# Reordering the GCN stage of a two-layer graph and mixture-of-experts kernel: VectorE applies one norm before it adds the other graph's residual, and GpSimd and VectorE do three more pieces of work in another order

## The chip, the cores and the metric

The kernel runs on one NeuronCore of a Trainium2 chip. The metric is the device time of one execution in microseconds (us), given as the median of several executions. The core's engines run side by side and meet only at semaphores: TensorE (PE in the profile; its weight loads are PEld), VectorE (DVE), ScalarE (ACT), GpSimd (POOL) and SyncE (SP, which issues plain DMAs here). Each engine takes its instructions in the order in which its program lists them.

## The reference

The input is `x` (16 graphs, 512 nodes, 256 features) and a 512x512 adjacency for each graph. Four blocks follow one another, each with a layer norm ahead of it and a residual around it:

```python
x = x + gcn(_layernorm(x), adj, W1, b1, W2, b2, W3, b3)   # relu(adj@(x@W1)+b1), relu(adj@(.@W2)+b2), adj@(.@W3)+b3
x = x + moe8(_layernorm(x), Wr, br, W1, b1, W2, b2)       # softmax over 8 experts, top 2
x = x + attention(_layernorm(x), adj, Wp, bp, C)          # 8 heads, tanh(adj * scores)
x = x + moe64(_layernorm(x), gate_w, w1, w3, w2, ...)     # 64 experts, top 2, and a shared expert
```

The change touches only the first block. Its stage in the kernel also does the norm and the router of the second block: which two experts each token goes to, and at which row of which expert's buffer it is stored.

## The kernel before

The phases run one after the other: `gcn_phase`, `moe0_phase`, `attention_phase`, `moe1_phase`, `combine_phase`. `x` stays in SBUF throughout.

`gcn_phase` works on the 16 graphs in 8 couples. Couple q holds graphs 2q (h = 0) and 2q+1 (h = 1). Every engine has its own function `couple(q, first, last)`, an order written out by hand, and `couples` runs it for q = 0 to 7. All products are done in two parts (a high part that ScalarE rounds and copies out, and a low part that VectorE makes by subtraction, always at line 123), so each product is three matmuls.

The router of a graph trails its GCN by one couple: in couple q the engines do the GCN of couple q and the norm and routing of couple q-1. The names that matter, with the lines of the profile:

- TensorE, in this order: `mix(q,0)`, `mix(q,1)` (L387 to L389), `route_turn(q-1,0)` (transposes, L130), `layer_one` of both graphs, with `route_logits(q-1,0)` between (L462), `route_turn(q-1,1)`, `support` of both with `route_logits(q-1,1)` between (L413 to L418), `route_counts(q-1,0)` (L794, L796), `layer_two(q,0)`, `route_counts(q-1,1)`, `layer_two(q,1)`, `support` again, and `layer_out` of both graphs (L117 to L119).
- `mix(q,h)` waits until the low part of the adjacency is there (`adj_lo`, VectorE's `split_adj(q,h)`, two halves), and until the PSUM that it overwrites has been added to x: for `mix(q,1)` that is `residual_stats(q-1,1)`.
- `route_counts(q,h)` waits for `member_ready`, which VectorE raises at the end of `route_choose(q,h)` (L676 to L701).
- VectorE: `norm1_stats` and `norm1_apply` (the first norm of the next couple: L138, L143 and L157), `residual_stats` (adds the bias-corrected output to x at L649 and then takes the second norm's statistics, L138 and L143), `norm2_apply` (L157), `route_scores`, `route_choose`, `route_rows` (L708 to L718, which gives the rows to scatter to), and the low parts `split_mix`, `split_layer`, `split_support`, `split_x`, `split_adj`.
- GpSimd: `scale1` and `scale2` turn the variances into reciprocal standard deviations (L150, L152) for the first and second norm, `add_bias` adds the last layer's bias to x (L314), `scatter(q,h,k)` writes the token numbers (L328) and starts four indirect DMAs (L333), which store the tokens in the experts' buffers.
- ScalarE copies the high parts out of PSUM; for the layers it writes `a_feath` (L537) and `a_feat` (L539) for each half of the features.

`norm2_apply(q,h)` waits for `scale2(q,h)`; `scale2(q,h)` needs the statistics of `residual_stats(q,h)`; and GpSimd comes to it only after everything that stands before it in its program. `scatter(q,h,0)` waits for `route_rows(q,h)`.

Of the kernel before, what the change touches and what calls it, by code (L numbers as in the profile page):

```python
# [170 lines left out]
def gcn_phase(nc, a, m, sb):  # L171

    x, adj, ident = m["x"], m["adj"], m["ident"]
    with ExitStack() as ctx:
# [117 lines left out]
        @block.gpsimd  # L292
        def _(pool):
            pool.memset(m["half"][:], -0.5).then_inc(init_pool, 1)
            pool.memset(zeros[:, :, 0:D], 0.0).then_inc(init_pool, 1)
            pool.memset(zeros[:, :, D:DW], 1.0).then_inc(init_pool, 1)
            pool.memset(xn2[:, :, :, D:DW], 0.0).then_inc(init_pool, 1)
            pool.wait_ge(init_pool, 4)

            def scale1(q, h):  # L300
                g = 2 * q + h
                pool.wait_ge(ln1_step, 2 * g + 2)
                norm_scale(pool, mv1[:, h], m["half"], rs1[:, h], ln1_rs, 2 * g, mark_pool)

            def scale2(q, h):
                g = 2 * q + h
                pool.wait_ge(ln2_step, 2 * g + 2)
                norm_scale(pool, mv2[:, h], m["half"], rs2[:, h], ln2_rs, 2 * g, mark_pool)

            def add_bias(q, h):  # L310
                g = 2 * q + h
                pool.wait_ge(xn1_ready, g + 1)
                for t in range(T):
                    ins = pool.tensor_tensor(x[:, g * T + t, :], x[:, g * T + t, :], bias3[:], ALU.add)  # L314
                ins.then_inc(biased, 1)

            def scatter(q, h, k):

                g = 2 * q + h
                if k == 0:  # L320
                    pool.wait_ge(rows_ready, g + 1)
                else:
                    pool.wait_ge(scattered[h], 16 * (2 * T * q + T))
                own_wait(pool, mark_pool)
                at = 5 * q + 2 * k + h
                pool.wait_ge(token_step, 5 * q + 1)
                own_wait(pool, mark_pool)
                pool.tensor_scalar(xn2[:, h, :, D].bitcast(U32), token[:], float(k * TOK + h * N), None, ALU.add)\  # L328
                    .then_inc(token_step, 1)
                pool.wait_ge(token_step, at + 2)  # L330
                own_wait(pool, mark_pool)
                for t in range(T):
                    pool.indirect_dma_start(  # L333
                        out=m["moe0_in"], out_offset=bass.IndirectOffsetOnAxis(ap=rows[:, h, k, t:t + 1], axis=0),
                        in_=xn2[:, h, t, :], in_offset=None).then_inc(scattered[h], 16)

            def next_tokens(q):
                pool.wait_ge(token_step, 5 * q + 5)
                own_wait(pool, mark_pool)
                pool.tensor_scalar(token[:], token[:], float(2 * N), None, ALU.add).then_inc(token_step, 1)  # L340

            def couple(q, first, last):
                if not first:
                    scale2(q - 1, 0)
                add_bias(q, 0)
                if not first:
                    scale2(q - 1, 1)
                add_bias(q, 1)
                if not first:
                    scatter(q - 1, 0, 0)  # L350
                if not last:
                    scale1(q + 1, 0)
                    scale1(q + 1, 1)
                if not first:
                    scatter(q - 1, 1, 0)
                    scatter(q - 1, 0, 1)
                    scatter(q - 1, 1, 1)
                    next_tokens(q - 1)

            scale1(0, 0)  # L360
            scale1(0, 1)
            pool.wait_ge(s_w, 16 * 9)
            pool.tensor_copy(token[:], m["consts"][:, C_TOK:C_TOK + T]).then_inc(token_step, 1)
            couples(pool, NQ, couple)
            scale2(NQ - 1, 0)
            scale2(NQ - 1, 1)
            for k in range(2):
                for h in range(2):
                    scatter(NQ - 1, h, k)
            for h in range(2):  # L370
                pool.wait_ge(scattered[h], 16 * 2 * T * NQ)
# [226 lines left out]
        def _(dve):  # L598
# [44 lines left out]
            def residual_stats(q, h):  # L643
                g = 2 * q + h
                dve.wait_ge(biased, g + 1)
                for c in range(TB):
                    dve.wait_ge(out_done, TB * g + c + 1)
                    xc = x[:, bass.ds(g * T + 2 * c, 2), :]
                    dve.tensor_tensor(xc, xc, p_tok[h][:, 2 * c:2 * c + 2, :], ALU.add).then_inc(x1_ready, 1)  # L649
                dve.wait_ge(x1_ready, TB * g + TB)  # L650
                norm_stats(dve, x, g, st2[:, h], mv2[:, h], ln2_step, 2 * g, mark_dve)

            def norm2_apply(q, h):
                g = 2 * q + h
                dve.wait_ge(ln2_rs, 2 * g + 2)
                if not (isinstance(q, int) and q == 0):
                    dve.wait_ge(scattered[h], 16 * 2 * T * q)
                norm_apply(dve, x, g, mv2[:, h], rs2[:, h], xn2[:, h, :, 0:D], xn2_ready)
# [44 lines left out]
            def route_rows(q, h):  # L703

                g = 2 * q + h
                s = ROWS_STEPS * g
                dve.wait_ge(count_done, g + 1)
                dve.tensor_tensor(pos[:], count[:, 0:T, :], m["count0"][:].unsqueeze(1).broadcast_to([P, T, E0]),  # L708
                                  ALU.add).then_inc(rows_step, 1)
                dve.wait_ge(rows_step, s + 1)  # L710
                dve.tensor_tensor(m["count0"][:], m["count0"][:], count[:, T, :], ALU.add)
                dve.tensor_tensor(own[:], oh[:], pos[:].unsqueeze(1).broadcast_to([P, 2, T, E0]), ALU.mult)\
                   .then_inc(rows_step, 1)
                dve.wait_ge(rows_step, s + 2)
                dve.tensor_reduce(ownpos[:], own[:], AX, ALU.add).then_inc(rows_step, 1)
                dve.wait_ge(rows_step, s + 3)

                dve.scalar_tensor_tensor(out=rows[:, h], in0=idf[:], scalar=float(REGION), in1=ownpos[:],  # L718
                                         op0=ALU.mult, op1=ALU.add).then_inc(rows_ready, 1)

            def couple(q, first, last):
                if not first:
                    residual_stats(q - 1, 1)
                    split_adj(q, 1)
                    norm2_apply(q - 1, 0)
                split_mix(q, 0)
                if not first:
                    norm2_apply(q - 1, 1)
                split_mix(q, 1)
                split_layer(q, 0, one_feat, one_lo)  # L730
                if not first:
                    route_scores(q - 1, 0)
                split_layer(q, 1, one_feat, one_lo)
                split_support(q, 0, sup1_hi, sup1_lo)
                if not first:
                    route_choose(q - 1, 0)
                split_support(q, 1, sup1_hi, sup1_lo)
                if not first:
                    route_scores(q - 1, 1)
                    route_rows(q - 1, 0)  # L740
                    route_choose(q - 1, 1)
                split_layer(q, 0, two_feat, two_lo)
                if not last:
                    norm1_stats(q + 1, 0)
                if not first:
                    route_rows(q - 1, 1)
                if not last:
                    norm1_stats(q + 1, 1)
                split_layer(q, 1, two_feat, two_lo)
                if not last:  # L750
                    norm1_apply(q + 1, 0)
                split_support(q, 0, sup2_hi, sup2_lo)
                if not last:
                    split_x(q + 1, 0)
                    norm1_apply(q + 1, 1)
                split_support(q, 1, sup2_hi, sup2_lo)
                if not last:
                    split_x(q + 1, 1)
                residual_stats(q, 0)
                if not last:  # L760
                    split_adj(q + 1, 0)
# [17 lines left out]
            dve.wait_ge(w_split, 1)  # L779
            low_part(dve, wl[:], w[:], wh[:]).then_inc(w_split, 1)  # L780
            couples(dve, NQ, couple)
            residual_stats(NQ - 1, 1)
            norm2_apply(NQ - 1, 0)
            norm2_apply(NQ - 1, 1)
            for h in range(2):
                route_scores(NQ - 1, h)
# [1050 lines left out]
```

## Time and profile before

| | |
|---|---|
| median of 3 executions | 2629.91 us (2626.95 to 2634.7) |
| the profiled execution | 2634.7 us, its span in the trace 2632.6 us |
| PE busy over the span | 2124.5 us (81%) |
| DVE busy | 1672.1 us (64%) |
| ACT busy | 1201.1 us (46%) |
| POOL busy | 862.2 us (33%) |
| PE's first matmul | at 25.95 us of the span |
| the last matmul of the GCN itself | starts at 477.11 us |

The `gcn_phase` takes about the first fifth of the span. The busy time of PE is modelled from pipelined matmuls, so whether TensorE truly never waits is read from the distances between the starts of its instructions rather than from the busy share. In rows of the timeline the columns are: start (us), duration (us), engine, line, operation, output <- input, shapes, and in brackets the idle time ahead of it with the engine that ended it.

### The profile page before, as it was taken

The page shows a single profiled execution, that of the slowest core. Times are in us where ns is not written, and L with a number is a line of the kernel's source. Part 1 is how long each engine was busy: PE and PEld are TensorE (multiplying, and loading weights), DVE is VectorE, ACT ScalarE, POOL GpSimd, SP SyncE. Part 2 cuts the span into 40 slices and gives each one's busy share as a digit, 9 for nine tenths or more (in the row PEclk, how much of TensorE's full clock was granted, in tenths as well). Part 3 has the DMA queues.
Part 4 walks back from the last instruction along what each step waited for, and adds up shares of the span by engine and source line. Part 5 has one row for each costly group of instructions (what it writes and reads, how often), then busy time and mean ns, then how long its engine had stood idle before and what let it go on. Part 6 is the DMA issues. An engine that isn't in the chain of part 4 may idle for free. (4 is left out here: it accounts for less than half of the span.)

```text
span 2632.6 us, 40044 instructions
## 1 busy us (share of the span) xinstructions
PE 2124.5 (81%) x12480; PEld 1588.2 (60%) x12480; DVE 1672.1 (64%) x3583; ACT 1201.1 (46%) x1660; POOL 862.2 (33%) x965
## 2 busy tenths in 40 slices
PE   6999999459999999488888887788887588788840
PEld 5988888358888888244444444444444466666630
DVE  5787777336666666377767677777676355555537
ACT  3444444046666666144444444444444255555530
POOL 2456445413333333011111111222111255555540
PEclk9999999679999999689889899998899799999975
DMA  6345541155555554322111111111110244444429
GB/s 244 133 172 189 199 155 42 56 189 175 174 180 184 175 165 122 115 73 87 61 64 49 52 48 50 50 53 64 52 34 3 70 136 149 138 129 139 142 95 352
DMA packets 149602, 313.17 MB, mean 119 GB/s; under 512 B 37580, under 2 KB 85041, under 8 KB 145424
## 3 DMA queue, kind: packets, MB, share of 16 engines
q1 hardware_dynamic: 117264, 269.86, 30.7%
q0 software_dynamic: 32256, 42.40, 4.7%
q8 instruction: 30, 0.49, 0.1%
q14 instruction: 52, 0.43, 0.0%
HBM read 205.78 MB, written 152.64 MB: 136 GB/s over the span
## 5 line engine op out<-in xcount | busy, mean ns | idle before, releaser
L1358 ACT ACTIVATE c_att<-c_att 128x1024 f32<-128x1024 f32 x256 | 270.9, 1058 | 267.3 <-DVE c_att L1449 225.5
L1693 POOL DMA_INDIRECT moe_y<-d_y,d_goal x256 | 252.0, 984 | 226.6 <-ACT d_y L1664 148.6
L1449 DVE TENSOR_TENSOR c_att<-c_p_s,adj 128x1024 f32<-128x1024 f32 x256 | 299.4, 1220 | 32.2 <-PE c_p_s L1271 18.7
L866 POOL DMA_INDIRECT moe_y<-b_y,b_goal x160 | 171.1, 1069 | 366.2 <-DVE b_y L948 327.4
L117 PE MATMUL b_p_y<-b_w2h,b_hh 128*128 128x256 f32 x640 | 186.8, 292 | 6.8 <-DVE b_hl L123 6.8
L1280 PE MATMUL c_p_o<-c_att,c_xp 128*32 128x512 f32 x1024 | 164.1, 718 | 30.0 <-ACT c_att L1358 20.5
L1271 PEld LDWEIGHTS c_p_s<-c_xcth,c_xpth 32*128 32x128 f32 x512 | 44.8, 205 | 222.6 <-DVE c_att L1449 178.9
L118 PE MATMUL b_p_y<-b_w2l,b_hh 128*128 128x256 f32 x640 | 178.8, 279 | 0.0
L119 PE MATMUL b_p_y<-b_w2h,b_hl 128*128 128x256 f32 x640 | 178.5, 279 | 0.0
L1271 PE MATMUL c_p_s<-c_xcth,c_xpth 32*128 32x512 f32 x512 | 114.3, 564 | 77.5 <-DVE c_att L1449 68.8
L123 DVE TENSOR_TENSOR b_hl<-b_ht,b_hh 128x512 fp32r<-128x512 f32 x160 | 110.7, 692 | 103.8 <-ACT b_ht L1062 101.5
L333 POOL DMA_INDIRECT moe_in<-a_xn,a_rows x128 | 141.6, 1107 | 57.5 <-issue 36.1
L123 DVE TENSOR_TENSOR d_xl<-d_p_tr,d_xh 128x1024 fp32r<-128x1024 f32 x64 | 78.4, 1225 | 114.0 <-ACT d_xh L1654 109.2
L1219 POOL DMA_INDIRECT moe_in<-c_xn,c_rows x128 | 131.1, 1024 | 53.9 <-issue 39.4
L150 POOL TENSOR_SCALAR c_rs<-c_mv 128x4 f32<-128x4 f32 x32 | 7.1, 222 | 397.6 <-DVE c_mv L143 397.6
L117 PE MATMUL b_p_h<-b_xh,b_w1h 128*128 128x512 f32 x320 | 127.6, 399 | 3.6 <-DVE b_w1l L123 3.6
L117 PEld LDWEIGHTS b_p_y<-b_w2h,b_hh 128*128 128x128 f32 x640 | 120.3, 188 | 15.2 <-DVE b_hl L123 15.1
L118 PE MATMUL b_p_h<-b_xl,b_w1h 128*128 128x512 f32 x320 | 127.5, 398 | 0.0
L119 PE MATMUL b_p_h<-b_xh,b_w1l 128*128 128x512 f32 x320 | 127.4, 398 | 0.0
L1061 ACT ACTIVATE b_hh<-b_p_h,b_b 128x512 fp32r<-128x512 f32 x160 | 110.3, 689 | 29.0 <-PE b_p_h L119 12.2
L1676 ACT ACTIVATE d_hh<-d_ht 128x512 fp32r<-128x512 f32 x64 | 40.4, 631 | 180.9 <-DVE d_ht L1731 136.7
L130 PE MATMUL d_p_tr<-consts,d_xin 128*128 128x128 f32 x512 | 77.9, 301 | 55.4 <-DMA d_xin<-moe_in 38.4
(238 smaller groups left out, 6099.5 us busy)
## 6 DMA issues: line engine op xcount, KB each, us to landing
b_w<-in_moe_w SPq DMA_DIRECT2D x80, 512.0 KB, 5.2
moe_in<-a_zeros SPq DMA_DIRECT2D x65, 520.0 KB, 11.2
d_xin<-moe_in SPq DMA_DIRECT2D x64, 520.0 KB
adj<-in_adj SPq DMA_DIRECT2D x32, 1024.0 KB, 5.4
b_xin<-moe_in SPq DMA_DIRECT2D x40, 520.0 KB, 5.4
c_g<-moe_y SPq DMA_DIRECT2D x32, 512.0 KB
moe_y<-c_zeros SPq DMA_DIRECT2D x32, 512.0 KB, 7.1
d_w<-in_moe_w SPq DMA_DIRECT2D x64, 256.0 KB
```

The source lines that it names most:

```text
L117: pe.matmul(out, lh, rh, start=start, stop=False)
L118: pe.matmul(out, lh, rl, start=False, stop=False)
L119: return pe.matmul(out, ll, rh, start=False, stop=stop)
L123: return dve.tensor_tensor(low, whole, high.bitcast(F32), ALU.subtract)
L333: pool.indirect_dma_start(out=m["moe0_in"], out_offset=bass.IndirectOffsetOnAxis(ap=rows[:, h, k, t:t + 1], axis=0), in_=xn2[:, h, t, :], ...
L866: pool.indirect_dma_start(out=m["moe0_y"], out_offset=bass.IndirectOffsetOnAxis(ap=goal[:, h, t:t + 1], axis=0), in_=y[:, h, t, :], in_off ...
L1219: pool.indirect_dma_start(out=m["moe1_in"], out_offset=bass.IndirectOffsetOnAxis(ap=rows[:, h, k, t:t + 1], axis=0), in_=xn3[:, h, t, :], ...
L1271: mm = pe.matmul(p_s[:, i, :], left[r, f, tok], right[r, f, :], start=(n == 0), stop=(n == 2))
L1280: mm = pe.matmul(p_o[DH * i:DH * i + DH, f, :], xp[:, t, c:c + DH], att[:, u % 2, i, :], start=(t == 0), stop=(t == T - 1))
L1358: act.activation(part, part, ACT.Tanh).then_inc(att_ready, 1)
L1449: ins = dve.tensor_tensor(att[:, u % 2, 2 * i:2 * i + 2, :], p_s[:, 2 * i:2 * i + 2, :], adj[:, h, t, :].unsqueeze(1).broadcast_to([P, 2, ...
L1693: pool.indirect_dma_start(out=m["moe1_y"], out_offset=bass.IndirectOffsetOnAxis(ap=goal[:, h, t:t + 1], axis=0), in_=y[:, h, t, :], in_off ...
```

## The change

Four things move, all in `gcn_phase`; no instruction is added or removed.

- VectorE, start of a couple (and in the tail behind the last couple): `norm2_apply(q-1,0)` stands ahead of `residual_stats(q-1,1)` and `split_adj(q,1)` instead of behind them.
- VectorE, middle of a couple: `norm1_stats(q+1,0)` moves ahead of `route_rows(q-1,0)`; `route_choose(q-1,1)` moves behind `split_layer(q,0)` of layer two; `route_rows(q-1,1)` moves behind `split_layer(q,1)` of layer two.
- GpSimd: `scale1(q+1,0)` stands ahead of `scatter(q-1,0,0)` instead of behind it.

```diff
@@ GpSimd, couple
                 add_bias(q, 1)
+                if not last:
+                    scale1(q + 1, 0)
                 if not first:
                     scatter(q - 1, 0, 0)
                 if not last:
-                    scale1(q + 1, 0)
                     scale1(q + 1, 1)
@@ VectorE, couple
                 if not first:
+                    norm2_apply(q - 1, 0)
                     residual_stats(q - 1, 1)
                     split_adj(q, 1)
-                    norm2_apply(q - 1, 0)
                 split_mix(q, 0)
...
                 if not first:
                     route_scores(q - 1, 1)
+                if not last:
+                    norm1_stats(q + 1, 0)
+                if not first:
                     route_rows(q - 1, 0)
+                split_layer(q, 0, two_feat, two_lo)
+                if not first:
                     route_choose(q - 1, 1)
-                split_layer(q, 0, two_feat, two_lo)
-                if not last:
-                    norm1_stats(q + 1, 0)
-                if not first:
-                    route_rows(q - 1, 1)
                 if not last:
                     norm1_stats(q + 1, 1)
                 split_layer(q, 1, two_feat, two_lo)
+                if not first:
+                    route_rows(q - 1, 1)
@@ VectorE, behind the last couple
+            norm2_apply(NQ - 1, 0)
             residual_stats(NQ - 1, 1)
-            norm2_apply(NQ - 1, 0)
             norm2_apply(NQ - 1, 1)
```

## Rows read from the trace of the kernel before

**Rows 1.** Busy time by stage: stage, its length, busy time of each engine, clock, DMA.
```profile
225.00:275.00 50.00, 49.76 (x329) 44.90 (x328) 39.20 (x96) 22.92 (x33) 31.04 (x36) 1.00 0.53 191
```

**Rows 2.** Timeline of PE between the layer-two products of couple 4.
```profile
282.56 0.39 PE L119 MATMUL a_p_step<-a_adjh,a_suml 128*128 128x512 f32 x1
282.79 0.19 PE L794 MATMUL a_p_pos<-a_member,tri 128*128 128x40 bf16 x1
```

**Rows 3.** Timeline of DVE in the same stretch.
```profile
279.09 0.18 DVE L708 TENSOR_TENSOR a_pos<-a_p_pos,count 128x32 f32<-128x32 f32 x1
...
279.89 0.17 DVE L718 SCALAR_TENSOR_TENSOR a_rows<-a_idf,a_ownpos 128x8 uint32<-128x8 f32 x1
279.98 0.18 DVE L676 TENSOR_REDUCE a_sm<-a_ex 128x4 f32<-128x32 f32 x1
...
282.44 0.19 DVE L701 TENSOR_TENSOR a_member<-a_oh 128x32 bf16<-128x32 f32 x1
284.29 0.69 DVE L123 TENSOR_TENSOR a_featl<-a_feat,a_feath 128x512 fp32r<-128x512 f32 x1 [1.05 <-issue]
```

**Rows 4.** Timeline of POOL the last two scatters and the second norm's scale.
```profile
302.13 0.97 POOL L333 DMA_INDIRECT moe_in<-a_xn,a_rows  x1 [0.30 <-issue]
...
305.09 0.34 POOL L328 TENSOR_SCALAR a_xn<-a_token 128x4 uint32<-128x4 f32 x1
...
308.87 1.93 POOL L333 DMA_INDIRECT moe_in<-a_xn,a_rows  x1 [0.30 <-DVE a_mv L143]
...
312.14 0.22 POOL L340 TENSOR_SCALAR a_token<-a_token 128x4 f32<-128x4 f32 x1
...
312.74 1.04 POOL L152 TENSOR_TENSOR a_rs<-a_rs,half 128x4 f32<-128x4 f32 x1
```

**Rows 5.** Timeline of DVE at the start of couple 5.
```profile
305.26 1.50 DVE L649 TENSOR_TENSOR x<-x,a_p_step 128x512 f32 x2
...
308.76 2.33 DVE L123 TENSOR_TENSOR a_adjl<-adj,a_adjh 128x1024 fp32r<-128x1024 f32 x2
314.03 2.86 DVE L157 TENSOR_SCALAR a_xn<-x,a_mv,a_rs 128x256 f32 x4 [2.94 <-POOL a_rs L152]
```

**Rows 6.** Timeline of PE: second mix of couple 5, and the transposes behind it.
```profile
311.22 0.39 PE L387 MATMUL a_p_step<-a_adjh,a_feath 128*128 128x512 f32 x1
...
316.95 0.55 PE L130 MATMUL a_p_tr<-consts,a_xn 128*128 128x128 f32 x3
```

**Rows 7.** Last couple and tail: PE, DVE and POOL.
```profile
453.62 0.19 PE L794 MATMUL a_p_pos<-a_member,tri 128*128 128x40 bf16 x1
...
460.81 0.69 DVE L123 TENSOR_TENSOR a_featl<-a_feat,a_feath 128x512 fp32r<-128x512 f32 x1 [2.03 <-ACT a_feat L539]
...
463.94 0.22 POOL L328 TENSOR_SCALAR a_xn<-a_token 128x4 uint32<-128x4 f32 x1
...
469.87 0.24 POOL L328 TENSOR_SCALAR a_xn<-a_token 128x4 uint32<-128x4 f32 x1
...
481.67 0.69 PE L130 MATMUL a_p_tr<-consts,a_xn 128*128 128x128 f32 x2 [4.28 <-DVE a_xn L157]
```

**Rows 8.** Couple 1: the second norm's scale on POOL, and PE's second mix.
```profile
77.50 1.86 POOL L152 TENSOR_TENSOR a_rs<-a_rs,half 128x4 f32<-128x4 f32 x1
...
84.47 0.39 PE L387 MATMUL a_p_step<-a_adjh,a_feath 128*128 128x512 f32 x1
```

**Rows 9.** Clock around idle stretches of PE, columns as in the first group.
```profile
479.00:481.00 2.00, 0.00 (x0) 0.00 (x0) 1.85 (x10) 0.00 (x0) 0.38 (x2) 0.50 0.00 0
...
2043.00:2052.00 9.00, 7.78 (x27) 6.15 (x28) 1.70 (x3) 3.97 (x4) 0.00 (x0) 0.50 0.00 0
...
2516.00:2522.00 6.00, 0.06 (x1) 0.06 (x2) 1.41 (x2) 2.33 (x4) 1.27 (x2) 0.55 0.01 0
2522.00:2526.00 4.00, 4.00 (x14) 3.52 (x15) 2.36 (x7) 2.62 (x5) 0.64 (x1) 0.50 0.25 69
2526.00:2528.00 2.00, 2.00 (x9) 1.59 (x8) 2.00 (x3) 1.20 (x3) 1.39 (x3) 0.78 0.98 359
```

More of the change, by code:

```diff
@@ L739, in couple @@
                     route_scores(q - 1, 1)
-                    route_rows(q - 1, 0)
-                    route_choose(q - 1, 1)
-                split_layer(q, 0, two_feat, two_lo)
                 if not last:
@@ L745, in couple @@
                 if not first:
-                    route_rows(q - 1, 1)
+                    route_rows(q - 1, 0)
+                split_layer(q, 0, two_feat, two_lo)
+                if not first:
+                    route_choose(q - 1, 1)
                 if not last:
```

## The prediction

> **What bounds the kernel now.** I read the busy time by stage first. The stage that the change touches runs from the first matmul at 25.95 us to about 500 us. In the eight stretches of 50 us between 75 and 475 us TensorE is busy for 49.76 to 50.00 us each and the granted clock is 1.00, the higher level (2.4 GHz); [rows 1] is one of them. VectorE has 27.9 to 40.4 of the 50 us to do and GpSimd 22 to 32. So this stage is TensorE's: whatever the other engines do in another order gains nothing here unless TensorE waits less, and it hardly waits. I then read the timeline, where the question is not how busy VectorE is but by how much it is ahead of TensorE at each semaphore. The couples are (453.62 - 282.79)/3 = 56.9 us apart [rows 2, 7]. In each there are two places at which TensorE has next to no slack.
>
> The first is `route_counts(q-1,1)`. In couple 4 the last matmul of `layer_two(q,0)` starts at 282.56 and the counts start at 282.79, one matmul's pace of 0.23 later [rows 2]. The member table that they wait for was finished at 282.44 + 0.19 = 282.63 [rows 3]. The slack is 0.16 us.
>
> The second is the start of `mix(q,1)`, in couple 5 at 311.22 [rows 6]. It needs `residual_stats(q-1,1)` and the first half of `split_adj(q,1)`. That split started at 308.76 and its first half was done at 308.76 + 2.33/2 = 309.93 [rows 5]: a slack of 1.3 us. `norm2_apply(q-1,0)`, which stood behind it, then waited 2.94 us more, until 314.03, for GpSimd's `scale2(q-1,0)`, because GpSimd was still issuing the scatters of the couple before and came to that scale only at 312.4 [rows 4, 5]. Its own reader, the transposes, starts at 316.95 [rows 6]. So this norm is late by nature, and what stands ahead of it matters more.
>
> **The change part by part.** No instruction is added or taken away, so only waits count. Let A be the start of `route_counts(q-1,1)` on TensorE.
>
> *`route_choose(q-1,1)` behind `split_layer(q,0)`.* The second half of `split_layer(q,0)` waits for ScalarE's copy of the result of `layer_two(q,0)`, which is just what TensorE finishes ahead of the counts. It runs from 284.29 to 284.98 [rows 3]. Only then may the choice start, and it takes from 279.98 to 282.63, that is 2.65 us [rows 3]. The member table comes at 284.98 + 2.65 = 287.63 instead of 282.63, and the counts, with `layer_two(q,1)` and everything else of TensorE behind them, start 287.63 - 282.79 = 4.84 us late. This is in couples 1 to 7: 7 x 4.84 = 33.9 us. `norm1_stats(q+1,0)`, now ahead of `route_rows(q-1,0)`, takes some 2.0 us, as the same instructions do for the second norm between 306.76 and 308.76 [rows 5]. It lies ahead of 284.29, where the choice leaves 2.65 us and 1.05 were idle already [rows 3], so it costs nothing; if that cover were gone, it would be another 2.0 us in each of the couples.
>
> *`route_rows(q-1,1)` behind `split_layer(q,1)`.* GpSimd has three scatters left behind these rows. In the last couple the split's second half ends at 460.81 + 0.69 = 461.50, with A at 453.62: A + 7.9 [rows 7]. The rows take from 279.09 to 280.06, 0.97 us [rows 3], and a semaphore between two engines about 0.25 us, as from the end of the scale at 313.78 to 314.03 [rows 4, 5]. GpSimd starts the second scatter at A + 9.1. Plain scatters take 469.87 - 463.94 = 5.93 us [rows 7], one with a `split_adj` of VectorE beside it 312.14 - 305.09 = 7.05 [rows 4]. With one `split_adj` left in that stretch the three take 5.93 + 7.05 + 5.93 = 18.9, to A + 28.0. From the token step to the end of the scale it is 313.78 - 312.14 = 1.64 [rows 4], to A + 29.7.
>
> The longer scatter is one in which a DMA instruction took 1.93 us instead of 0.97, with `split_adj` running from 308.76 [rows 4, 5]. The Trainium skill says the same of the port (GPSIMD Engine Reference, Key points): GpSimd shares its SBUF interfaces with VectorE and contends with instructions of two SBUF inputs, as this subtraction is. By that rule the split that now comes after the scatters no longer lengthens one; without it the three scatters would take 20.0 us and the sum would be 6 x 1.1 = 6.7 us more.
>
> *`norm2_apply(q-1,0)` ahead of `residual_stats(q-1,1)`.* VectorE takes its program in order, so the residual, the statistics and both halves of `split_adj(q,1)` now stand behind a wait for GpSimd's scale. Scale at A + 29.7; semaphore 0.25; the apply 2.86, with `add_bias` beside it as before [rows 5]; then from the start of the residual to the first half of the split 309.93 - 305.26 = 4.67 [rows 5]. `mix(q,1)` may start at A + 37.5. TensorE gets there 311.22 - 282.79 = 28.4 us behind A [rows 2, 6]. It waits 9.1 us in every couple that has scatters in front of it, couples 2 to 7: 54.6 us. What is queued behind on VectorE, `split_mix(q,0)` and `norm2_apply(q-1,1)`, has TensorE's 5.5 us of `mix(q,1)` as cover, and I put it at nothing.
>
> Couple 1 has no scatters in front. Its scale ends at 77.50 + 1.86 = 79.36, `mix(1,1)` started at 84.47 [rows 8], and the same chain gives 79.36 + 0.25 + 2.86 + 4.67 = 87.1: 2.7 us.
>
> *The tail.* Scatters start at A + 9.1, three of 5.93, scale 1.64, semaphore 0.25: A + 28.8, and the apply between half of 2.86 (nothing beside it) and 2.86: the transposes start at A + 30.2 to 31.7, where they started at 481.67 - 453.62 = A + 28.05 [rows 7]. That is 2.1 to 3.6 us; I take 2.5, nearer to the apply without `add_bias`.
>
> *`scale1(q+1,0)` ahead of the first scatter* costs GpSimd nothing: its statistics now come first, and the first scatter has no one waiting, as the second now starts only at A + 9.1.
>
> *The clock.* After TensorE fell idle at 477.4, for 4.28 us [rows 7], the granted clock was 0.50 (1.2 GHz) in the stretch from 479 [rows 9]. In the idle time of 6.52 us up to 2521.94 it fell too, and it came back about 44% into the stretch from 2526, at some 2526.9: 5.0 us of work at half pace, 2.5 us lost [rows 9]. The bounds per wait are 0, if a wait of 5 us is too short for it, and 4.5, as in the stretch of 9 us at 0.50 from 2043, which also followed a wait of 6.4 us but had sparser work in it [rows 9]. TensorE's work here is dense, so I take 2.5. Seven waits of 4.8 and six of 9.1 us: 13 x 2.5 = 32.5 us. The loss behind the counts also delays the rows and so the scatters; it isn't hidden by the second wait. The Trainium skill has the same as a warning (TensorE: Matmul & The Clock Gate, HAM oscillation): a wait in every turn of a loop makes the clock fall again in every turn. By it this loop, whose clock is never below 1.00 now, would pay at each wait; without it the sum would be the waits alone.
>
> **The sum.** 33.9 + 54.6 + 2.7 + 2.5 = 93.7 us of waits, and 32.5 for the clock: 126 us. The profiled execution took 2634.7 us, 2.1 more than its span and 4.8 above the median of the runs. Against it I get 2761 us, against the median of 2629.9, which is the forecast, 2756 us. The later phases only start later.
>
> **The rivals.**
>
> *The clock stays up.* 2630 + 94 = 2724 us. For it: nothing says how a wait of 4.8 us compares with the 4.28 and 6.52 of the trace in dense work. Against it: it fell within some 2 us of idleness at 477 and at 2516.
>
> *The clock stays down longer.* At 4.5 us for each of 13 waits, 58.5 us, the time is 2782 us. For it: the stretch at 2043; against it: the work here is dense.
>
> *Only the counts wait.* If GpSimd were done with the scatters by the time VectorE has its statistics, the second wait would shrink to nothing, as its 9.1 us hang wholly on GpSimd: 33.9 + 2.7 + 7 x 2.5, 2684 us. Against it: in the kernel before VectorE already waits 2.94 us there, from a place later in its program.
>
> *Not slower.* `norm2_apply(q-1,0)` is the last thing ahead of the transposes: they start 0.51 us behind the last matmul of the mix, 0.28 more than its pace of 0.23, and an earlier norm would save that, 6 x 0.28 = 1.7 us, for 2628 us. It decides only if `scale2(q-1,0)` is ready before VectorE reaches it at 305.3, while GpSimd's program has it at 313.8, and if the choice is ready by 282.79. Both fail by several us.
>
> **How the numbers follow.** The forecast gets 0.80, the clock that stays up 0.06, the clock that stays down 0.08, only the counts 0.04, not slower 0.02. The range is from 2728, waits alone and a little of the clock, to 2785, the longest clock loss. A difference of 0.3%, 8 us, is about what a measurement of this kernel can tell from no change. Only the last case could be within it; slower has 0.97, the same 0.02, faster 0.01.
>
> **What would show it.** In the profile after: couples some 18 to 19 us longer from couple 2 on; TensorE waiting in each couple at L794 for the member table (L701), 4.8 us, and at the second block of L387 for `a_adjl`, 9 us; VectorE idle about 7 us or more ahead of L157, for POOL's L152; GpSimd idle ahead of the second scatter; the clock at 0.50 behind both waits. The stage's end would lie about 126 us later, the rest unchanged. The prediction is wrong if one of the two waits is missing, if the clock stays at 1.00, or if a third wait appears, for instance `layer_out(q,0)` for `split_support(q,0)`, behind which VectorE is now some 1 us later.

## The result, and the profile after

The changed kernel takes 2746.07 us (median of 4, 2743.22 to 2766.49) against 2630.47 for the kernel before (median of 4): the ratio is 1.0467, 95% interval 1.0421 to 1.0514. It is slower, by 115.6 us; forecast were 126, and 2756 us within 2728 to 2785. All 21 executions of it on record lie between 2738.28 and 2778.27 us; the profiled one, whose rows follow, took 2738.28, its span 2736.1. On another occasion the two were run again beside each other: 2731.67 against 2611.5 us, ratio 1.0466 (1.0439 to 1.0494), 120.2 us. The kernel before is some 20 us faster in that session, and all experiments below are compared with the runs of before that were made beside them.

Where the time comes from is plain from TensorE's waits between 30 and 620 us of the kernel after (total, times, longest). The line numbers are up to three higher here: L388, L797, L702 and L463 are L387, L794, L701 and L462 of the kernel before. There the same view had nothing in the couples but 0.4 us ahead of the next to last matmul of the last one, and in the tail one wait of 4.6 us at the counts, one of 4.3 at the transposes and two of 1.1 at the logits.

```profile
PE a_p_step L388 <- DVE a_adjl L123: 59.2, 7, 10.0
PE a_p_pos L797 <- DVE a_member L702: 37.4, 8, 4.7
PE a_p_tr L130 <- DVE a_xn L157: 7.1, 1, 7.1
PE a_p_log L463 <- ACT a_xt L552: 2.2, 2, 1.1
```

Two waits that did not exist: at the second mix (L388) in seven couples for the low part of the adjacency, and at the counts (L797) for the member table, seven in the couples and one of 4.5 us in the tail, as before. The busy time by stage, answering to [rows 1]:

```profile
225.00:275.00 50.00, 36.77 (x199) 31.46 (x200) 30.29 (x100) 14.74 (x24) 16.51 (x20) 0.86 0.35 130
425.00:475.00 50.00, 41.01 (x252) 36.73 (x251) 30.79 (x63) 17.33 (x24) 24.26 (x28) 0.90 0.47 168
```

TensorE is busy for 37 to 41 of 50 us where it was busy for 49.8, and the granted clock is 0.86 to 0.90 where it was 1.00. No other engine has more to do. The counts, in timelines of PE and DVE of couple 5, answering to [rows 2, 3]:

```profile
418.65 0.19 PE L797 MATMUL a_p_pos<-a_member,tri 128*128 128x40 bf16 x1 [4.72 <-DVE a_member L702]
```

```profile
415.26 0.69 DVE L123 TENSOR_TENSOR a_featl<-a_feat,a_feath 128x512 fp32r<-128x512 f32 x1 [1.53 <-ACT a_feat L540]
415.87 0.18 DVE L677 TENSOR_REDUCE a_sm<-a_ex 128x4 f32<-128x32 f32 x1
...
418.40 0.19 DVE L702 TENSOR_TENSOR a_member<-a_oh 128x32 bf16<-128x32 f32 x1
```

The choice (L677 to L702) now starts when the split has ended that had to wait for ScalarE, and takes the same 2.7 us as before. TensorE stands still for 4.72 us. The second mix of couple 6, with what stands ahead of it, in timelines of POOL, DVE and PE, answering to [rows 4 to 6]:

```profile
429.31 0.23 POOL L328 TENSOR_SCALAR a_xn<-a_token 128x4 uint32<-128x4 f32 x1 [7.17 <-DVE a_rows L719]
...
431.77 1.91 POOL L333 DMA_INDIRECT moe_in<-a_xn,a_rows  x1 [0.30 <-issue]
...
441.66 0.97 POOL L333 DMA_INDIRECT moe_in<-a_xn,a_rows  x1 [0.31 <-issue]
...
448.77 0.22 POOL L340 TENSOR_SCALAR a_token<-a_token 128x4 f32<-128x4 f32 x1
...
449.37 1.04 POOL L152 TENSOR_TENSOR a_rs<-a_rs,half 128x4 f32<-128x4 f32 x1
```

```profile
440.55 2.36 DVE L123 TENSOR_TENSOR a_adjl<-adj,a_adjh 128x1024 fp32r<-128x1024 f32 x2
450.67 2.79 DVE L157 TENSOR_SCALAR a_xn<-x,a_mv,a_rs 128x256 f32 x4 [7.75 <-POOL a_rs L152]
453.38 1.27 DVE L650 TENSOR_TENSOR x<-x,a_p_step 128x512 f32 x2
...
456.65 2.33 DVE L123 TENSOR_TENSOR a_adjl<-adj,a_adjh 128x1024 fp32r<-128x1024 f32 x2
```

```profile
448.53 0.39 PE L390 MATMUL a_p_step<-a_adjh,a_featl 128*128 128x512 f32 x1
457.90 0.80 PE L388 MATMUL a_p_step<-a_adjh,a_feath 128*128 128x512 f32 x1 [8.99 <-DVE a_adjl L123]
```

Read from the top: GpSimd begins the second scatter at 429.31, 10.7 us behind the counts, because the rows come only then; three scatters later its scale ends at 450.41; VectorE has stood at L157 for 7.75 us; then come apply, residual, statistics and split, and only at 457.90 may TensorE go on, 9.0 us late. The clock behind the two waits (stage, length, busy times, clock, DMA), answering to [rows 9]:

```profile
453.20:457.90 4.70, 0.00 (x0) 0.00 (x0) 4.40 (x13) 0.00 (x0) 1.07 (x2) 0.50 0.00 0
457.90:463.30 5.40, 5.39 (x13) 4.24 (x14) 5.07 (x7) 0.00 (x0) 4.84 (x6) 0.50 0.58 181
463.40:468.00 4.60, 4.60 (x25) 3.88 (x25) 1.38 (x2) 2.04 (x3) 0.00 (x0) 0.99 0.89 289
```

Thirteen matmuls in 5.4 us at 0.50, then 25 in 4.6 us: the first 5.4 us of work run at half pace.

### The profile page after: what moved, and what is told of

Same layout as the page of the kernel before. It is cut to its first block and busy times, and to the rows that moved or that the text cites. A ratio compares the mean times of both kernels' runs of the same rounds, so it can differ in the third digit from the quotient of the medians.

```text
span 2736.1 us, 40044 instructions
## 1 busy us (share of the span) xinstructions
PE 2148.7 (79%) x12480; PEld 1599.4 (58%) x12480; DVE 1677.8 (61%) x3583; ACT 1201.8 (44%) x1660; POOL 863.8 (32%) x965
## 5 line engine op out<-in xcount | busy, mean ns | idle before, releaser
L1283 PE MATMUL c_p_o<-c_att,c_xp 128*32 128x512 f32 x1024 | 172.2, 751 | 29.4 <-ACT c_att L1361 20.5
L119 PE MATMUL b_p_y<-b_w2h,b_hl 128*128 128x256 f32 x640 | 178.6, 279 | 0.0
L333 POOL DMA_INDIRECT moe_in<-a_xn,a_rows x128 | 135.9, 1062 | 57.6 <-issue 34.8
L119 PE MATMUL b_p_h<-b_xh,b_w1l 128*128 128x512 f32 x320 | 127.3, 398 | 0.0
L388 PE MATMUL a_p_step<-a_adjh,a_feath 128*128 128x512 f32 x128 | 58.1, 454 | 85.0 <-DVE a_adjl L123 59.2
```

The costliest lines, as they stand in the source:

```text
L119: return pe.matmul(out, ll, rh, start=False, stop=stop)
L333: pool.indirect_dma_start(out=m["moe0_in"], out_offset=bass.IndirectOffsetOnAxis(ap=rows[:, h, k, t:t + 1], axis=0), in_=xn2[:, h, t, :], ...
L1283: mm = pe.matmul(p_o[DH * i:DH * i + DH, f, :], xp[:, t, c:c + DH], att[:, u % 2, i, :], start=(t == 0), stop=(t == T - 1))
```

## The experiments

The couples of the GCN repeat well from trace to trace: the last matmul starts at 593.1 and 593.9 us in two traces of the kernel after, and at 476.3 in tail_warm, whose couples are those of the kernel before, against 477.1. The phases behind them vary by up to 26 us. So beside the medians I read the start of the GCN's last matmul, in the row of L119 under `a_sumh` (instructions, shortest/median/longest ns, first and last start). Before and after:

```profile
L119 PE MATMUL a_p_step<-a_sumh,a_adjl x256: 277/283/283, 67.7 to 477.1; 128*128 128x256 f32 x128
```

```profile
L119 PE MATMUL a_p_step<-a_sumh,a_adjl x256: 274/283/283, 66.9 to 593.1; 128*128 128x256 f32 x128
```

| kernel | last matmul, us | against before | median, us | before beside it | ratio (95%) |
|---|---|---|---|---|---|
| after | 593.1 | +116.0 | 2746.07 | 2630.47 | 1.0467 (1.0421 to 1.0514) |
| after_again | 593.9 | +116.8 | 2731.67 | 2611.5 | 1.0466 (1.0439 to 1.0494) |
| choose_back | 561.7 | +84.6 | 2705.51 | 2607.3 | 1.0403 (1.0354 to 1.0451) |
| norm_back | 528.1 | +51.0 | 2665.93 | 2607.3 | 1.0244 (1.0204 to 1.0284) |
| both_back | 496.7 | +19.6 | 2631.7 | 2607.3 | 1.0097 (1.0069 to 1.0125) |
| stats_back | 509.2 | +32.1 | 2649.36 | 2611.29 | 1.0127 (1.0081 to 1.0174) |
| rows_late | 479.5 | +2.4 | 2625.82 | 2611.5 | 1.0062 (1.0042 to 1.0082) |
| norm_first | 545.4 | +68.3 | 2680.79 | 2611.29 | 1.0258 (1.0207 to 1.0309) |
| scale_early | 534.4 | +57.3 | 2691.22 | 2611.29 | 1.0318 (1.0263 to 1.0373) |
| warm | 567.4 | +90.3 | 2699.7 | 2607.3 | 1.0347 (1.0311 to 1.0384) |
| tail_warm | 476.3 | -0.8 | 2606.86 | 2611.29 | 0.9982 (0.9958 to 1.0006) |

**choose_back.** The choice goes back in the kernel after:

```diff
                     route_rows(q - 1, 0)
+                    route_choose(q - 1, 1)
                 split_layer(q, 0, two_feat, two_lo)
-                if not first:
-                    route_choose(q - 1, 1)
```

> The changed kernel with route_choose(q-1,1) put back ahead of split_layer(q,0). Theory (two separate waits, one for each move, and a clock loss behind each): TensorE no longer waits for the member table, the wait ahead of the second mix stays at 9 to 10 us in couples 2 to 7, since GpSimd's second scatter still starts behind split_layer(q,1). Waits 59.2 + 2.8 in the tail, clock 6 x 2.5: about 2630 + 77 = 2707 us. Rival (the wait for the member table is what makes the rows and so GpSimd late, so both waits have one cause): the second wait shrinks by some 4.7 us too and the time falls to about 2670 us.

Measured: TensorE's waits at the second mix are 58.0 us in seven, as long as ever. So they don't come from the choice. But the member table is still waited for, which I had not put in the expectation:

```profile
PE a_p_step L388 <- DVE a_adjl L123: 58.0, 7, 9.9
PE a_p_pos L796 <- DVE a_member L702: 10.7, 6, 1.8
```

Six waits of 1.5 to 1.8 us, in couples 1 to 6: `norm1_stats(q+1,0)`, 2.0 us, now stands ahead of the choice, and the choice had 0.16 us of slack. The forecast had priced just this, 2.0 us per couple should the cover be gone; putting the choice back takes the cover away. The last couple has no statistics ahead and no wait. The median is 98.2 us over the kernel before. The theory's 77 lacked these waits and the clock's fall behind three of them; the last matmul came 84.6 us later, and the other 13.6 of the 98.2 lie in the tail, whose transposes wait 7.0 us against 4.28, and in the later phases.

**norm_back.** The kernel after, with the early apply put back in the couples:

```diff
                 if not first:
-                    norm2_apply(q - 1, 0)
                     residual_stats(q - 1, 1)
                     split_adj(q, 1)
+                    norm2_apply(q - 1, 0)
```

> The changed kernel with norm2_apply(q-1,0) put back behind split_adj(q,1) inside the couples (the tail keeps its new order). Theory: only the waits for the member table stay, 7 x 4.7 us, with 7 x 2.0 us of clock and 2.8 us of the tail: 2630 + 50 = 2680 us. Rival (GpSimd's late scatters hold TensorE by another way too, now at the transposes behind the second mix): some 2700 us or more.

Measured: 32.9 us in the seven waits for the member table, none at the second mix, and the last matmul 51.0 us later than before, about as the theory has it (33 us of waits; half-pace work behind them, which costs some 17 us by the clock's rows, for which it had 14). The apply is now late for the transposes by 1.2 us in two couples and by 0.2 to 0.3 in three. The median, 58.6 us over the kernel before, lies above the 50.

**both_back.** Both edits together.

> The changed kernel with both put back; what stays is norm1_stats(q+1,0) ahead of route_rows(q-1,0), route_rows(q-1,1) behind split_layer(q,1), scale1(q+1,0) ahead of the first scatter, and the new order of the tail. Theory: these cost TensorE nothing within a couple, and the tail 2 to 3 us: 2632 us, no wait of TensorE between 32 us and the last couple's end. Rival (the late rows or the early scale cost by themselves): 2640 us or more, with a new wait in the couples.

Measured: 19.6 us in the last matmul, ratio 1.0097. The theory's zero was wrong: the waits of 1.5 to 1.8 us for the member table are there, 10.7 us in six, and the clock falls behind four of them; the transposes wait another 3.0 us in four couples. The rival's number was nearer, and its cause, the late rows or the early scale, was still to be told from the early statistics.

**stats_back.** Beside both, the first norm's statistics go back behind the split:

```diff
                 if not first:
                     route_scores(q - 1, 1)
-                if not last:
-                    norm1_stats(q + 1, 0)
-                if not first:
                     route_rows(q - 1, 0)
                     route_choose(q - 1, 1)
                 split_layer(q, 0, two_feat, two_lo)
                 if not last:
+                    norm1_stats(q + 1, 0)
                     norm1_stats(q + 1, 1)
```

> As both_back, and norm1_stats(q+1,0) is put back behind the layer-two split too; what stays is route_rows(q-1,1) behind split_layer(q,1), scale1(q+1,0) ahead of the first scatter, and the tail's order. Theory (the 15.2 us of waits for the member table in both_back are the 2.0 us of statistics that then stand ahead of the choice): no wait for the member table is left in the couples and the GCN's last matmul starts at 477 to 479 us as before, against 496.7 in both_back; the tail costs 2.7 us: about 3 us over the kernel before. Rival (the late rows or the early scale make the choice late): the waits of 1.8 us stay and with them some 20 us.

Measured: the first half of the theory holds, no wait for the member table is left in the couples. But the time did not come back; a third wait took its place, six of 4.0 to 4.2 us ahead of the transposes and one of 7.0 in the tail:

```profile
PE a_p_tr L130 <- DVE a_xn L157: 31.8, 7, 7.0
```

The timeline of GpSimd in this kernel says why. The counts of this couple start at 298.63:

```profile
302.86 0.23 POOL L150 TENSOR_SCALAR a_rs<-a_mv 128x4 f32<-128x4 f32 x1 [24.10 <-DVE a_mv L143]
303.17 1.04 POOL L152 TENSOR_TENSOR a_rs<-a_rs,half 128x4 f32<-128x4 f32 x1
304.19 0.23 POOL L328 TENSOR_SCALAR a_xn<-a_token 128x4 uint32<-128x4 f32 x1
```

`scale1(q+1,0)` still stood ahead of the first scatter while its statistics were late again, so the first scatter, whose rows had long been there, started 5.6 us behind the counts and all four were pushed back.

**rows_late.** The early scale goes back too:

```diff
                 add_bias(q, 1)
-                if not last:
-                    scale1(q + 1, 0)
                 if not first:
                     scatter(q - 1, 0, 0)
                 if not last:
+                    scale1(q + 1, 0)
                     scale1(q + 1, 1)
```

> As stats_back, and scale1(q+1,0) is put back behind the first scatter; what stays of the change is route_rows(q-1,1) behind split_layer(q,1) and the tail's order. In stats_back TensorE waited 4.2 us ahead of the transposes in six couples; its trace has the first scatter start only behind scale1(q+1,0), 5.6 us after the counts. Theory (the early scale without early statistics delays the first scatter, and so all four): the second norm's scale is ready 30 to 31 us after the counts instead of 35.2, the waits ahead of the transposes fall under 1.5 us, and the GCN's last matmul starts at 477 to 482 us against 509.2: 3 to 8 us over the kernel before. Rival (the late rows alone make GpSimd late): the waits of 4.2 us stay, and some 30 us.

Measured: the last matmul at 479.5, three waits of 1.2 us and two of 0.2 ahead of the transposes, and otherwise none in the couples. The early scale was the cause in stats_back; the late rows cost some 2.4 us in the couples, little more than the 0.8 by which two traces of the same couples differ. The rest of its 0.6% is the tail, in which the transposes wait 7.0 us against 4.28, and the phases behind.

**norm_first.** The kernel before with the early apply alone, in couples and tail.

> The kernel before with the early norm2_apply alone (in the couples and the tail). Theory (the second wait comes from VectorE standing behind GpSimd's scale, which is late for its scatters, whether the rows come early or late): waits of 9 to 10 us ahead of the second mix in couples 2 to 7 and 2.4 in couple 1, no wait for the member table, the clock at half pace behind six waits: the GCN's last matmul at 477 + 58 + 15 = 550 us, the tail 1.9 us shorter than before: some 70 us slower. Rival (the late rows are what makes GpSimd late, so that without them there is little to wait for): under 30 us slower.

Measured: 55.9 us of waits at the second mix, the clock at half pace behind the six long ones, the last matmul 68.3 us later, the median 69.5 us. With the rows as early as they were before, GpSimd is just as late: the wait does not come from the late rows. The trace of the kernel before shows why. Its second scatter starts here, 9.0 us behind the counts at 282.79, without any late rows:

```profile
291.76 0.46 POOL L328 TENSOR_SCALAR a_xn<-a_token 128x4 uint32<-128x4 f32 x1
```

and its scale ends 31.0 us behind them (31.8 in the kernel after). The 51.0 us of norm_back and the 68.3 here make 119.3, against 116.0 for the whole change: the two costs add up. The tail's transposes wait 2.2 us instead of 4.3.

**scale_early.** The kernel after, and the second norm's scale goes ahead of the last scatter of the couple:

```diff
             def couple(q, first, last):
-                if not first:
-                    scale2(q - 1, 0)
                 add_bias(q, 0)
...
                 if not first:
                     scatter(q - 1, 1, 0)
                     scatter(q - 1, 0, 1)
+                scale2(q, 0)
+                if not first:
                     scatter(q - 1, 1, 1)
                     next_tokens(q - 1)
```

> The changed kernel with GpSimd's scale2(q,0) taken ahead of the last of the four scatters of couple q instead of behind it. Theory (the second wait hangs on GpSimd's program order): the norm's scale is ready some 6 us earlier, the wait ahead of the second mix falls from 9.5 to 2 or 3 us in couples 2 to 7, and the clock mostly stays up behind it: some 50 us faster than the changed kernel, the GCN's last matmul at about 540 us against 593. Rival (something else than the scale's place holds it, as the landing of the scatters, for which the norm also waits): the waits stay over 7 us.

Measured in TensorE's waits between 30 and 560 us:

```profile
PE a_p_pos L796 <- DVE a_member L701: 37.4, 8, 4.7
...
PE a_p_step L387 <- DVE a_adjl L123: 8.9, 5, 2.4
PE a_p_step L387 <- issue: 2.4, 2, 1.3
```

One scatter out of the way, and the wait at the second mix falls from 59.2 to 11.3 us; the last matmul moves from 593.1 to 534.4. That settles the mechanism: the wait is GpSimd's program order. The median is only 40 us under after_again's; its four runs spread from 2666.46 to 2706.68, and without the longest the median is 2681.17, 50 us under.

**warm.** The kernel after, with matmuls that serve nothing while TensorE waits; one of the two places:

```diff
                 layer_two(q, 0)
                 if not first:
+                    warm_step(q, 34)
                     route_counts(q - 1, 1)
```

> The changed kernel with matmuls that serve nothing in TensorE's two waits (34 of 256 columns ahead of the counts, 70 ahead of the second mix, 16 of them in couple 1), into PSUM that nobody reads; all work is still done. Theory (28.8 us of the loss in the trace is half-pace work behind the waits): the clock stays at its higher level and the couples get some 4 us shorter: 2746 - 28 = 2718 us. Rival (the waits alone are the loss, what the clock takes is given back by shorter waits): no change, 2746 us.

Measured: the granted clock stays at 1.00 from 28.7 to 571 us, and the last matmul comes 25.7 us earlier than in the kernel after. The median is 92.4 us over before, where the changed kernel is 120.2 over it in its other session. The rest of the loss is the waits themselves.

**tail_warm.** The kernel before, with the early apply in the tail only and the same filling there.

> The kernel before with the early norm2_apply in the tail alone, and matmuls that serve nothing (16, 8, 6 and 8 of them) in TensorE's waits of the tail, so that transposes and logits run at full pace; the couples stay as they were. Theory: the transposes start 1.9 us earlier and each of two sets of logits takes about 1.8 instead of 3.6 us: the first load of the next phase some 4 to 6 us earlier than at 543.1, 0.2% of the time, near the bound of what can be told. Rival: the tail hangs on GpSimd's last scatters and VectorE's routing, and no more than the 1.9 us show.

Measured: transposes at 478.84 instead of 481.67, the first set of logits takes 1.95 us instead of 3.6, the second 3.4, since the clock fell after all at 485.7. The next phase's first load of tokens is issued at 539.8 instead of 543.1. Of these 3.3 us 0.8 were there at the last matmul already, so the tail gave some 2.5, under the 4 to 6 of the theory and little over the rival's 1.9. That is too little for a verdict: 0.9982 (0.9958 to 1.0006). It is the one version whose trace is shorter in this stage, and whether it beats the kernel before remains unclear.

## Why the prediction was right, point by point

**TensorE is the bound and has almost no slack at two semaphores.** Right. Moving 2.7 us of VectorE's work past a slack of 0.16 us and one wait for GpSimd past a slack of 1.3 us cost 4.4% of the kernel with not one instruction more.

**The counts: 33.9 us.** Measured 32.9 in seven waits (37.4 less the 4.5 of the tail), 4.6 to 4.7 each against 4.84. norm_back shows it alone.

**The second mix: 54.6 us and 2.7 in couple 1.** Measured 59.2 with couple 1, which has 2.36 of it; the six others wait 8.8 to 10.0 us against 9.1. The chain was sound: GpSimd started 10.7 us behind the counts, which is the 9.1 of the sum and the clock's loss, the scale ended 21.1 us later against 20.6. The term mis-sized here is how long the scatters take. I had one long DMA instruction in them, tied to a `split_adj`, and no other: 18.9 us for three scatters. In the rows above they take 448.77 - 429.31 = 19.5, and the long instruction (1.91, at 431.77) lies beside a subtraction in `split_x` from 431.62 to 432.85. All six stretches ahead of the long waits have such an instruction there, of 1.56 to 1.92 us. In three of them a second long one lies beside `split_adj`, of 2.02 to 2.05 us, and these three end in the waits of 9.97 us; in the other three, with waits of 8.8 to 9.1, the same instruction at the same place takes 0.97. Ahead of couple 4's wait of 9.97 it looks like this, in timelines of DVE and POOL, where the rows above have 440.55 and 441.66:

```profile
290.38 2.33 DVE L123 TENSOR_TENSOR a_adjl<-adj,a_adjh 128x1024 fp32r<-128x1024 f32 x2
291.50 2.05 POOL L333 DMA_INDIRECT moe_in<-a_xn,a_rows  x1 [0.30 <-issue]
```

The other trace of this kernel, after_again, has five such instructions and five waits of 10 us, 61.2 us in all. So the 9.1 fits the three shorter waits in part by luck: the one long instruction was forecast at the wrong place. The rule of the Trainium skill (GPSIMD Engine Reference, Key points) agrees with both kinds of long ones: the subtraction in `split_x` too has two SBUF inputs. But such an instruction beside the scatter is not enough for a delay, as the 0.97 shows, and what decides it stays open; taking one split out of the stretch need not save the 1.1 us per couple that I gave it. The forecast also took the start of the second scatter, 9.1 us behind the counts, from the late rows; in the kernel before it was 9.0 already (see norm_first), so the late rows explain next to nothing of this wait.

**The tail: 2.5 us.** Measured 7.06 less 4.28, 2.8 us, and the next phase's first load of tokens is 662.1 - 593.1 = 69.0 behind the last matmul instead of 66.0.

**The clock: 13 x 2.5 = 32.5 us.** Measured: half-pace work of 3.3 to 4.6 us behind each wait for the counts and of 4.5 to 5.5 behind each second mix, half of which sums to 28.8 us. The waits of 4.7 us bring it down less long than those of 9: 2.0 against 2.5 us lost. warm took 25.7 us back. This is the second term mis-sized, 28.8 us where I had 32.5. The rule of the Trainium skill (TensorE: Matmul & The Clock Gate, HAM oscillation), a wait in each turn of the loop makes the clock fall in each turn, is what the trace shows, in 13 of 13 of these waits. The rival in which the clock stays up would have given 2724 us.

**The sum.** 32.9 + 59.2 + 2.8 + 28.8 = 123.7. Off it go 1.7 us, as the transposes no longer wait the 0.28 us that they had in six couples, and 0.9 us at the start, where full pace came 1.9 us sooner. That leaves 121, and the next phase starts 662.1 - 543.1 = 119.0 us later; 2 us I can't place. In the first session 115.6 are left in the medians, in the second 120.2. The later phases have the same instructions, but take, from that load on to the end of the span, 2089.5 us in the profiled execution of before, 2074.0 in that of after and 2063.7 in after_again; in tail_warm, whose later phases come behind the couples of the kernel before, it is 2059.3. So this spread does not follow the change. Most of it lies in the phase of the 64 experts, which from its first load to its last scatter takes 474.6, 457.3 and 445.0 us in the three.

**What costs nothing.** The early statistics were hidden only by the late choice, as forecast: choose_back and both_back, without the late choice, pay 1.8 us per couple for them. `scale1` ahead of the first scatter was free only with early statistics: stats_back pays 4.2 us per couple. Both edits cost nothing inside the change and much outside it. The forecast named the first condition with its price; the second it stated as a reason ("its statistics now come first") without one.

**The rivals.** The clock that stays up and the one that stays down longer are out by the trace; only the counts waiting, by the 59.2 us; not slower, by the 115.6. The 119 us in the stage against 126 are closer than the terms: the second mix took 1.9 us more than forecast and the tail 0.3, the counts took 1.0 less and the clock 3.7, 2.6 us were gained that the sum had left out, and 2 us stay unplaced.

## What to carry to other kernels

In a loop whose bound is one engine that never waits, list its semaphores with their slack, when the producer's last instruction ends against when the bound engine arrives, and don't move anything ahead of a producer with less slack than it takes. An instruction that waits for a third engine moves with its wait: ask what the third engine is doing at that time, by its own program order, and which work now queues behind it. If moves are made as a set, undoing one more of them can make it slower (19.6 us in both_back, 32.1 in stats_back), so undo them one after the other and read the waits each time.

## What the runs showed that I had not expected

A wait of 1.8 us in dense work can also bring the clock to 0.50: in both_back this happened behind four of the six waits of 1.5 to 1.8 us for the member table, within 2 us of TensorE's going on, and it stayed there for 3.4 us. In choose_back it was three of six. The wait of 2.36 us in couple 1 did it in scale_early (0.50 from 86.9 us) and not in the kernel after, so the length of such a short wait does not settle it; what does is not shown. A cheap filling keeps it up: in warm TensorE's idle stretches of 0.5 to 1.8 us between useless matmuls and work never brought it down in 540 us.
